# A recommendation tower: nine instead of ten tables picked by one-hots in the first group

## The edit

The first group picks only nine tables. Its rows of the tenth are gathered by two more indirect DMAs, one for each tile, into `zT`, which holds the pairs later in the group. TensorE turns them beside the single row of each tile's last run, and ScalarE copies them into `ET` with one more activation. The tenth table is still loaded and split for the other groups. `picks_before` renumbers the picks behind the first group. ScalarE's copy of the first group's last pick moves into the loop over the tables.

```diff
--- before.py
+++ after.py
@@ -98,6 +98,16 @@
 PICK_UNITS = [list(range(k, min(k + 2, NX))) for k in range(0, NX, 2)]
 NPU = len(PICK_UNITS)
 
+FIRST = list(range(NX - 1))
+FIRST_UNITS = [[k for k in ks if k in FIRST] for ks in PICK_UNITS]
+
+
+def picks_before(g, k=0):
+
+    return NX * g + k - (NX - len(FIRST) if g else 0)
+
+
+
 DVE_RUNS = (1, 3)
 
 PROLOGUE_T = [range(0), range(0), range(0, 2), range(2, 3), range(3, 4), range(4, NT)] + [range(0)] * (NX - 6)
@@ -147,7 +157,7 @@
         def sem(name):
             return ctx.enter_context(nc.semaphore(name))
 
-        idx_sb = [sb(f"idx{h}", [P, TILES, NG], U32) for h in (0, 1)]
+        idx_sb = [sb(f"idx{h}", [P, TILES, NG + 1], U32) for h in (0, 1)]
         dense_sb = [sb(f"dense{h}", [P, TILES, D]) for h in (0, 1)]
         rows_sb = [sb(f"rows{n}", [P, GROUP], I32) for n in range(ROWRING)]
         E = sb("E", [P, ETILES, NG, D])
@@ -203,6 +213,7 @@
         dense_loaded = [sem(f"dense_loaded{h}") for h in (0, 1)]
         rows_loaded = [sem(f"rows_loaded{n}") for n in range(ROWRING)]
         raw_loaded = [sem(f"raw_loaded{n}") for n in range(STAGE)]
+        extra_gathered = [sem(f"extra_gathered{t}") for t in range(TILES)]
         gathered = [[sem(f"gathered{n}_{k}") for k in range(len(TRUNS))] for n in range(ETILES)]
 
         hi_ready = sem("hi_ready")
@@ -254,7 +265,7 @@
 
         def picked(g, k):
 
-            return g * NX + k + 1
+            return picks_before(g, k) + 1
 
         def l1_out(m):
 
@@ -322,7 +333,7 @@
                                ).then_inc(dense_loaded[g % 2], 16)
 
             def load_rows(g, k):
-                n = NX * g + k
+                n = picks_before(g, k)
                 if n >= ROWRING:
 
                     sync.wait_ge(onehot_ready, n - ROWRING + 1)
@@ -346,7 +357,7 @@
             load_raw(2)
             load_dense(0)
             for n in range(STAGE, NX):
-                if n + 1 < NX:
+                if n + 1 in FIRST:
                     load_rows(0, n + 1)
                 load_raw(n)
                 if n == STAGE + 1:
@@ -396,15 +407,22 @@
                                 in_=gathered_tables[table],
                                 in_offset=bass.IndirectOffsetOnAxis(ap=idx_sb[h][:, t, table:table + 1], axis=0),
                             ).then_inc(gathered[tile % ETILES][run], 16)
+                    if g == 0:
+                        pool.indirect_dma_start(
+                            out=zT[:, t, 0:D], out_offset=None, in_=picked_tables[NX - 1],
+                            in_offset=bass.IndirectOffsetOnAxis(ap=idx_sb[h][:, t, NG:NG + 1], axis=0),
+                        ).then_inc(extra_gathered[t], 16)
 
 
         @block.tensor
         def _(pe):
             def pick(g, k):
 
-                n = NX * g + k
+                n = picks_before(g, k)
                 unit, half = divmod(k, 2)
                 pe.wait_ge(onehot_ready, n + 1)
+                if g == 1 and k not in FIRST:
+                    pe.wait_ge(lo_ready, NX)
                 if half == 0:
                     wait_empty(pe, "PICK", g, unit)
                 for c in range(VC):
@@ -429,6 +447,9 @@
                     for k in range(n):
                         src = dense_sb[g % 2][:, t, :] if s + k == 0 else E[:, tile % ETILES, s + k - 1, :]
                         last = nc.tensor.transpose(bank[b][:, k * P:(k + 1) * P], src, ident[:, :])
+                    if g == 0 and run == NT - 1:
+                        pe.wait_ge(extra_gathered[t], 16)
+                        last = nc.tensor.transpose(bank[b][:, n * P:(n + 1) * P], zT[:, t, 0:D], ident[:, :])
                     last.then_inc(bank_full[b], 1)
 
             def gram(g, units):
@@ -522,7 +543,7 @@
                     last.then_inc(bank_full[b], 1)
 
 
-            for k in range(NX):
+            for k in FIRST:
                 pe.wait_ge(lo_ready, k + 1)
                 pick(0, k)
                 if k == 0:
@@ -564,12 +585,18 @@
                     if u - NT in DVE_RUNS:
                         continue
                     wait_full(act, "T", g, u)
-                    nc.scalar.activation(et_slots(u), t_rows(g, u), ACT.Copy
-                                         ).then_inc(bank_empty[bank_of(("T", g, u))], 1)
+                    last = nc.scalar.activation(et_slots(u), t_rows(g, u), ACT.Copy)
+                    if g == 0 and u % NT == NT - 1:
+                        t, n = u // NT, TRUNS[-1][1]
+                        last = nc.scalar.activation(
+                            ET[:, NQ * t:NQ * (t + 1), :, NF:SLOTS],
+                            bank[bank_of(("T", g, u))][:, n * P:(n + 1) * P].rearrange("d (f j q) -> d q j f", f=1, j=NJ),
+                            ACT.Copy)
+                    last.then_inc(bank_empty[bank_of(("T", g, u))], 1)
 
             def copy_picked(g, unit):
 
-                ks = PICK_UNITS[unit]
+                ks = PICK_UNITS[unit] if g else FIRST_UNITS[unit]
                 b = bank_of(("PICK", g, unit))
                 act.wait_ge(onehot_used, picked(g, ks[-1]))
                 s, n = NG + 1 + ks[0], len(ks)
@@ -662,15 +689,13 @@
                     act.wait_ge(w1a_loaded, 16 * 2)
                     nc.scalar.activation(w1p_hi[:, :, :], w1p_raw[:, :, :], ACT.Copy).then_inc(w1_hi_ready, 1)
 
-                for unit, ks in enumerate(PICK_UNITS):
+                for unit, ks in enumerate(FIRST_UNITS):
                     if ks[-1] == n - 1:
                         copy_picked(0, unit)
                 if n > 0:
                     copy_rows(0, PROLOGUE_T[n - 1])
             act.wait_ge(w2_loaded, 16)
             nc.scalar.activation(w2_hi[:, :, :], w2_raw, ACT.Copy).then_inc(w2_hi_ready, 1)
-            copy_picked(0, NPU - 1)
-            copy_rows(0, PROLOGUE_T[NX - 1])
             act.wait_ge(w1d_sum, 1)
             nc.scalar.activation(w1d_hi[:, :], w1a_raw, ACT.Copy).then_inc(w1_hi_ready, 1)
             act.wait_ge(w2_ready, 1)
@@ -758,7 +783,8 @@
             nc.vector.memset(zT[2 * P // 4:P, len(CHUNK) - 1, :], 0.0).then_inc(z_cleared, 1)
             dve.wait_ge(consts_loaded, 32)
             for n in range(NX):
-                make_onehot(0, n)
+                if n in FIRST:
+                    make_onehot(0, n)
 
                 dve.wait_ge(hi_ready, n + 1)
                 nc.vector.tensor_tensor(table_lo[:, n, :], raw[:, n % STAGE, :],
@@ -809,7 +835,7 @@
     vid = (VC * np.arange(P)[:, None] + np.arange(VC)[None, :]).astype(np.float32)
     host = {
         "dense": np.ascontiguousarray(inputs["r_dense_features"]).reshape(BATCH // P, P, D),
-        "idx": np.ascontiguousarray(ids[:, GATHERED]).reshape(BATCH // P, P, NG),
+        "idx": np.ascontiguousarray(ids[:, GATHERED + PICKED[-1:]]).reshape(BATCH // P, P, NG + 1),
 
         "rows": np.ascontiguousarray(ids[:, PICKED].T.reshape(NX, NGROUP, TILES, NJ, NQ).transpose(0, 1, 3, 2, 4)
                                      ).reshape(1, NX, BATCH),
```

## The program it belongs to

```python
e = jnp.stack([tbl_0[ids[:, 0]], ..., tbl_25[ids[:, 25]]], axis=1)
sd = jnp.einsum('bfd,bd->bf', e, dense)
ss = jnp.einsum('bfd,bgd->bfg', e, e)
z = jnp.concatenate([dense, sd, ss[:, iu, ju]], axis=1)
h = jnp.concatenate([z, dense], axis=1)
h = jnp.maximum(h @ W_top1 + b_top1, 0.0)
h = jnp.maximum(h @ W_top2 + b_top2, 0.0)
y = h @ W_top3
```

## The kernel as it stood

| | |
|---|---|
| time, median of 3 (lowest to highest) | 373.58 us (373.11 to 373.7) |
| profiled execution: its own time, and its span | 373.0 us, 371.2 us |
| TensorE matmul busy | 327.5 us, 88% of the span |
| VectorE busy | 262.9 us, 71% |
| GpSimd busy | 248.0 us, 67% |
| ScalarE busy | 147.2 us, 40% |

### Profiler output for the unedited kernel

One profiled execution on the slowest core, in us unless ns is written; L12 is line 12 of the kernel. 1 busy time (PEld: TensorE's weight loads), 2 busy tenths in 40 slices (PEclk: granted clock), 3 DMA queues, 4 the chain that ended last, 5 costly groups with the idle time before them and its releaser, 6 DMA issues.

```text
span 371.2 us, 10309 instructions
## 1 busy us (share of the span) xinstructions
PE 327.5 (88%) x4194; PEld 312.3 (84%) x4194; DVE 262.9 (71%) x745; ACT 147.2 (40%) x246; POOL 248.0 (67%) x260
## 2 busy tenths in 40 slices
PE   0776599999999999999999999999999999999265
PEld 0675589997999899997999899997999799998164
DVE  4889998958688667956796867956796868832012
ACT  2355553424515352535424352525343451536003
POOL 5877577777777777777777777777777777750000
PEclk9989999999999999999999999999999999999759
DMA  6999676472463436453556336443648236210400
GB/s 168 247 318 298 163 121 174 127 126 74 106 156 92 128 80 169 117 128 81 122 148 108 100 72 165 117 126 80 159 125 124 72 81 169 76 45 4 102 20 0
DMA packets 41559, 45.36 MB, mean 122 GB/s; under 512 B 21664, under 2 KB 34600, under 8 KB 41512
## 3 DMA queue, kind: packets, MB, share of 16 engines
q1 hardware_dynamic: 28021, 22.92, 26.2%
q0 software_dynamic: 8192, 16.79, 17.2%
q10 hardware_dynamic: 5299, 4.98, 4.7%
HBM read 38.47 MB, written 6.20 MB: 120 GB/s over the span
## 4 chain that ended last, share of the span: by engine, by line
PE 63%; DVE 18%; ACT 7%; DMA 6%; issue 4%; SPq 1%; ACTq 1%; DVEq 0%
PE bank_E L412 29%; PE bank_G L449 14%; DVE onehot L691 9%; PE bank_H L472 7%; PE bank_T L431 4%; DMA shared<-in_tbl 3%; PE bank_H L463 3%; ACT h1T_hi L626 2%; PE bank_H L431 2%; DVE table_lo L764 2%; PE bank_H L478 2%; ACT shared L621 2%; ACT ET L576 2%; DVE shared L733 2%; DMA squares<-shared 1%
## 5 line engine op out<-in xcount | busy, mean ns | idle before, releaser
L394 POOL DMA_INDIRECT E<-in_tbl,idx x256 | 247.8, 968 | 82.8 <-issue 77.2
L691 DVE TENSOR_SCALAR onehot<-rows,vid 128x256 fp32r<-128x256 int32 x640 | 200.7, 387 | 20.3 <-PE bank_E L412 15.9
L412 PE MATMUL bank_E<-onehot,table_hi 128*128 128x256 f32 x640 | 161.0, 290 | 20.8 <-DVE table_lo L764 20.8
L412 PE MATMUL bank_E<-onehot,table_lo 128*128 128x256 f32 x640 | 157.9, 286 | 0.0
L412 PEld LDWEIGHTS bank_E<-onehot,table_hi 128*128 128x128 f32 x640 | 124.4, 194 | 23.0 <-DVE table_lo L764 22.3
L412 PEld LDWEIGHTS bank_E<-onehot,table_lo 128*128 128x128 f32 x640 | 124.6, 195 | 0.0
L576 ACT ACTIVATE ET<-bank_E 128x512 f32<-128x512 f32 x40 | 32.7, 818 | 100.2 <-PE bank_E L412 97.2
L449 PEld LDWEIGHTS bank_G<-ET 128*54 128x54 f32 x2048 | 53.7, 130 | 5.7 <-issue 3.7
L449 PE MATMUL bank_G<-ET 128*54 128x54 f32 x2048 | 56.6, 214 | 1.9 <-DVE ET L698 1.6
L589 ACT ACTIVATE shared<-bank_G 119x432 f32<-119x432 f32 x64 | 34.0, 532 | 33.5 <-PE bank_G L449 31.6
L727 DVE TENSOR_TENSOR h1T_lo<-shared,h1T_hi 128x512 fp32r<-128x512 f32 x16 | 11.1, 697 | 37.9 <-ACT h1T_hi L626 37.9
(11 more groups left out here) (61 smaller groups left out, 284.1 us busy)
## 6 DMA issues: line engine op xcount, KB each, us to landing
rows<-in_rows SPq DMA_DIRECT2D x80, 128.0 KB, 4.5
shared<-in_tbl SPq DMA_DIRECT2D x10, 512.0 KB, 7.7
E<-in_tbl,idx POOLq DMA_INDIRECT x256, 2.6
squares<-shared ACTq DMA_DIRECT2D x16, 189.0 KB
squares<-shared SPq DMA_DIRECT2D x16, 189.0 KB
zT<-squares SPq DMA_DIRECT2D x62, 26.0 KB
dense<-in_dense SPq DMA_DIRECT2D x8, 128.0 KB
E<-in_w1p ACTq DMA_DIRECT2D x1, 768.0 KB, 7.3
```

The source lines that it names most:

```text
L394: pool.indirect_dma_start(out=E[:, tile % ETILES, table, :], out_offset=None, in_=gathered_tables[table], in_offset=bass.IndirectOffsetOnA ...
L412: last = nc.tensor.matmul(bank[bank_of(("PICK", g, unit))][:, half * GROUP:(half + 1) * GROUP], part[:, k, c * D:(c + 1) * D], onehot[:, n ...
L691: last = nc.vector.tensor_scalar(onehot[:, n % RING, c, :], rows_sb[n % ROWRING][:, :], vid[:, c:c + 1], None, op0=ALU.is_equal)
```

## A guess before measuring

VectorE was taken to set the pace in the first 56 us. Of 2.63 us removed, about 0.55 us was to last to the end: 373.58 - 0.55 = 373.0 us, range 372.0 to 374.2.

## On the chip

The edit cost 0.87% of the run time.

The changed kernel takes 376.96 us (median of 13 executions, 374.43 to 378.44) against 373.69 us before on the same chip (371.34 to 374.37). The ratio is 1.0087 with a 95% interval of 1.0063 to 1.0111: slower by 3.3 us, where 0.55 us of gain was forecast. The profiled execution took 378.16 us, with a span of 376.2 us, so it is one of the longer ones; its spans show the loss somewhat large.

What follows compares the result with a forecast made beforehand.

Steps and rivals of the forecast that it cites:

- 0.55 us of gain: VectorE's 16 one-hots and the copies that release the grams start about 0.55 us earlier, and this lasts to the end.
- the added gathers fall into GpSimd's wait for the low halves of the weights: On GpSimd, the two added gathers use existing waiting time, so the later gathers start when they did; no cost.
- the tenth pick of the first group as work taken away: The change removes TensorE's tenth pick of the first group, along with 2.63 us of one-hots on VectorE.
- the lower clock as the way to a slower end: TensorE's longer gaps before 55.6 lower its clock; 16 matmuls cost 2.1 us, giving 375.1 us; slower had chance 0.18.
- the 55.57 that the forecast gives for the grams: The second tile's first grams, at 56.12 us before, were to start about 0.55 us earlier.
- the removal of the 2.63 us of one-hots: VectorE drops the first group's tenth one-hots, 2.63 us, but idles for ScalarE's cast, so most does not reach the end.
- 43.75 + 0.45 + 1.06 = 45.26 against 45.73: On ScalarE: ninth pick's end, copy, cast of second-layer weights; VectorE's low half can start near 45.2 instead of 45.73.

## Looking back

### Why the prediction was wrong

**The main cause.** The changed kernel is 3.3 us slower (ratio 1.0087) because TensorE waits for the last gathers of the second tile, which land late behind nine loads of row numbers of 128 KB each. In the trace it waits 5.08 us, until 57.68, for a gather that was issued at 44.35 and took 13.29 us to land. With these nine loads cut to an eighth (16 of 128 partitions written, so that the second group picks by old row numbers, with the same work on every engine) the added gather landed in 3.6 us instead of 12.2, and the changed kernel took 371.73 us against 372.36 for the kernel before with the same cut: the whole loss was gone.

**The step that failed.** The prediction said that the added gathers fall into GpSimd's wait for the low halves of the weights, so that the later gathers start when they did, and put them at no cost. It looked at when gathers are issued and never at when they land. Even for the issue it was wrong: the first added gather stands ahead of all sixteen gathers of the second tile, not in that wait (timeline of GpSimd, changed kernel):

```profile
24.08 0.94 POOL L411 DMA_INDIRECT zT<-in_tbl,idx  x1 [0.31 <-issue]
```

The gather of the second tile's last run moved from 42.76 to 44.35, from 0.84 to 2.29 us behind the first of the row loads, and the second added one came at 45.60. Between 48 and 52 us, with part of the first six row loads still on its way, the gathers hardly moved. The queues of the changed kernel in these 4 us, then of the kernel before, with packets, MB and share of the 16 engines:

```profile
q1 hardware_dynamic: 302, 0.27, 69.1%
q0 software_dynamic: 29, 0.06, 7.4%
```
```profile
q1 hardware_dynamic: 339, 0.31, 73.9%
q0 software_dynamic: 16, 0.02, 2.1%
```

The row loads (q1) hold 69.1% of the engines' time for 0.27 MB, and the gathers (q0) get 7.4%, about one gather of 64 KB in 4 us, while GpSimd issues three or four. It was no better before the change, but then the second tile's last gather had landed at 49.6 and TensorE waited for none. The Trainium skill says on "DMA: Bandwidth & Descriptors", section "Issuing engines are not separate DMA queues", that DMAs of the scalar, sync and gpsimd engines run on the same 16 DMA engines and interleave. The trace agrees: the landing went from 3.6 to 12.2 us with the loads of another engine. Why the gathers get so small a share beside these loads, with the engines not full (the two queues make 76.5%), is not shown.

**What the missing pick did.** The forecast counted the tenth pick of the first group as work taken away. It had also kept TensorE busy until the gathers were there. Before, TensorE came to the turns of the second tile's fourth run at 52.70; now it was ready for them at 50.80, waited 1.14 us there and 5.08 us for the last run. With the two gathers added to the kernel before, which keeps its pick, TensorE waited 1.77 us in the trace, and the time rose by only 0.15% (-0.11 to 0.41%). With the change made without its gathers, TensorE waited 3.52 us in the trace, and the time rose by 0.48% (0.11 to 0.86%). Both together give 0.87% (0.63 to 1.11%). So the gathers alone cost less than the whole change, but the interval without them overlaps both others, and how the loss splits is not settled.

**The clock.** The prediction named the lower clock as the way to a slower end, and priced 16 matmuls at 2.1 us. It came, but as a follower of the wait: the granted clock was 0.50, the lower of its two levels (1.2 GHz), from 56 to 62 us, after 5 us of nearly idle TensorE. From the start of the next pick to the grams it took 61.71 - 58.02 = 3.69 us; before, the same pick took 2.16 us (53.22 to 55.38), so the clock cost some 1.5 us. The 2.1 us were too many, because they add up what a matmul takes from start to end, and neighbours overlap: the starts are 0.12 us apart at full clock and 0.21 at the lower one, which makes 1.5 us for 16. The rest is the wait: for grams at 55.6 the pick had to start near 53.4, and it started at 58.02, 4.6 us late. Together they are the 6.1 us between the 55.57 that the forecast gives for the grams and the measured 61.71. The end of this execution came 5.0 us late, and the median 3.3 us.

**What was right.** On VectorE's side the removal of the 2.63 us of one-hots left about half a microsecond only, as forecast, since ScalarE's cast now waits for the ninth pick and VectorE for the cast: the trace has VectorE idle for 1.68 us there. With the row loads cut in both kernels the grams of the second tile start at 55.28 against 55.85 us, 0.57 us earlier (0.77 counted from the ninth table's low half). The forecast was 0.55; its own terms, 43.75 + 0.45 + 1.06 = 45.26 against 45.73, give 0.47, so the close agreement is in part chance. With the cast put back ahead of the copy, and six of the nine row loads held back until the added gather had landed, the grams started 1.43 us earlier than with the loads held back alone, after taking out the head start of that execution.

**What stays open.** Holding six of the nine loads back until the added gather had landed let the grams start at 55.66, as forecast, but the time stayed at 376.76 us: TensorE stood still for 2.93 us inside a pick with no releaser in the trace. The kernel before with such a hold took 375.92 us and stood still for 3.03 us. Late code fits (one transfer of instructions between 52 and 64 us, where the kernel before had three, and TensorE went on about 1.4 us after it had ended), and was not isolated. Full DMA engines do not explain it alone: with the cast put back as well, a stretch of 5.78 us began while their share was 0.24. The Trainium skill says on "Runtime: NRT & Kernel Launch", section "Instruction fetch mechanics", that code comes in blocks of 16 KiB whose crossing is mostly hidden; if this is such a crossing, it was not hidden here, at 2.93 us and 5.78 us in two runs.

### What to carry to other kernels

When a change puts a DMA later in a queue, or brings its reader forward, look at when it lands and at what else is on the DMA engines between issue and landing; an issue time is not an arrival. Work taken off an engine that was covering a transfer can give nothing back, and a wait of several microseconds can cost the clock behind it as well, as the 5.08 us did here. Moving a burst of loads away from one victim can make another: here the loss went away only with a smaller burst, and that left out row numbers which the kernel needs.

### What was not expected of the hardware

The loads of row numbers can be costly for their size. Between 48 and 52 us, with part of the first six on its way, they took 69.1% of the DMA engines' time to move 0.27 MB; between 52 and 56 us, with later ones issued one by one, 19.2% for 0.23 MB. Why is open. The landing of a gather of 64 KB ranged from 3.6 us with these loads cut to 13.29 us among them.
